# State-space scan and experts on one chip: who makes the second half's B rows and parts, and where projection, tile 0's chain and gelu's table stand

### Which function is being tuned?

```python
# attention-like layer, on the layer-normed x (one batch row: L = 512 tokens, DIM = 128)
xn = _rmsnorm(x, norm_w)
proj = jnp.einsum('bld,pd->blp', xn, x_proj_w)
delta_lo, Bs, Cs = jnp.split(proj, [DT_RANK, DT_RANK + STATE], axis=-1)      # STATE = 64
delta = jax.nn.softplus(jnp.einsum('blr,dr->bld', delta_lo, dt_proj_w) + dt_proj_b)
A = -jnp.exp(A_log)
def step(h, inp):                     # within each chunk of 64 tokens, from h = 0
    dt, bt, ct, xt = inp
    dA = jnp.exp(dt[..., None] * A)
    h = dA * h + dt[..., None] * bt[:, None, :] * xt[..., None]
    y = jnp.einsum('mdn,mn->md', h, ct)
    return (h, y)
...
attn = jnp.einsum('bld,od->blo', y + x * D, out_proj_w)
x = x + _layernorm(attn)
# eight experts, top two, on the layer-normed x
gate = jax.nn.softmax(flat_x @ w_gate.T, axis=-1)
topk_scores, topk_idx = jax.lax.top_k(gate, TOP_K)
cw = (jax.nn.one_hot(topk_idx, N_EXPERTS) * topk_scores[..., None]).sum(axis=1)
h = jax.nn.gelu(jnp.einsum('td,edh->teh', flat_x, W1) + b1, approximate=False)
y = jnp.einsum('teh,ehd->ted', h, W2) + b2
out = jnp.einsum('ted,te->td', y, cw)
x = x + _layernorm(out)
```

### What does the change do?

Seven things are moved. (1) The second half's B rows, made by two ScalarE copies for each of two banks, one per parity of the tokens with the parity as scale, are now made by VectorE as products of the bank, read twice, with the parity, at steps 14 and 16. (2) The second half's B parts are copied into slots by GpSimd, in three pieces at steps 7, 9 and 11, in place of VectorE at step 14. (3) The second half's projections stand ahead of the step loop on TensorE, in place of the end of step 2. (4) C's rows of the first half are loaded ahead of three of the wide C loads. (5) Tile 0's chain stands one step sooner, ahead of the product of its step on VectorE; the second half of its out-projection stands ahead of the term sums of its step on TensorE, and the second take of sums is behind the chain. (6) The experts start at step 35 in place of 36. (7) Gelu's table is loaded ahead of the copy of tile 0's transposed second norm, and the pieces of preparation have new places.

```diff
--- before.py
+++ after.py
@@ -529,9 +529,10 @@
 
             store_c_full()
             store_c(0)
-            for p in range(C_RING):
+            widen_c(0)
+            load_c(0)
+            for p in range(1, C_RING):
                 widen_c(p)
-            load_c(0)
 
             sp.wait_ge(spread_zeroed_act, 1)
             sp.wait_ge(b_rep_ready, 2)
@@ -622,6 +623,18 @@
                 pool.wait_ge(cb_mid_ready, 2)
                 nc.gpsimd.tensor_tensor(cb_part[:, 2, later], cb_rest[:, later], cb_part[:, 1, later], ALU.subtract).then_inc(cb_lo_ready, 1)
 
+            def b_slots_of(n):
+
+                pool.wait_ge(cb_lo_ready, 2)
+                pool.wait_ge(b_turned, 2)
+
+                pool.wait_ge(made_ready, POOL_BEFORE[B_SLOTS_AT[n] + 1])
+                parts = cb_part[STATE:P, :, later].rearrange("p s (q t) -> p q s t", t=BLOCK)
+                many = min(PARTS, SLOTS - n * PARTS)
+                nc.gpsimd.tensor_copy(b_slots[STATE:P, :, n * PARTS:n * PARTS + many, :], parts[:, :, 0:many, :]).then_inc(b_slots_ready, 1)
+
+                pool.wait_ge(b_slots_ready, n + 2)
+
             def step_sizes():
                 pool.wait_ge(soft_ready, 2)
                 pool.wait_ge(soft_pos_ready, 2)
@@ -680,6 +693,9 @@
                     add_term(i)
                 if i == CB_LO_AT:
                     cb_lo()
+                for n, at in enumerate(B_SLOTS_AT):
+                    if i == at:
+                        b_slots_of(n)
                 if i == STEP_SIZES_AT:
                     step_sizes()
                 if i == U_REST_AT:
@@ -744,11 +760,6 @@
 
                 act.wait_ge(b_turned, 2 * h + k + 1)
                 act.wait_ge(pair_masks_ready, 1)
-                if h > 0 and k == 0:
-
-                    act.wait_ge(spread_masked, 2)
-                    for s in range(SPANS):
-                        act.wait_ge(spread_loaded[s], 16 * PAIRS)
                 blocks = slice(k * HBLOCKS // 2, (k + 1) * HBLOCKS // 2)
                 for odd in range(2):
                     last = nc.scalar.activation(b_rep[:, :, blocks, :, odd].rearrange("p k q n -> p q k n"),
@@ -854,9 +865,6 @@
                     u_hi(1)
                 if d == U_MID_AFTER:
                     u_mid(1)
-                if d == B_ROWS_AFTER:
-                    b_rows(1, 0)
-                    b_rows(1, 1)
                 for w in range(HCHUNKS):
                     if d == U_ROWS_AFTER[1][w]:
                         u_rows_of(1, w)
@@ -868,12 +876,11 @@
                 if d == TWICE * GROUP:
 
                     act.wait_ge(delta_ready, 2)
-                if d == FIRST_Z2_AFTER:
-                    turn_z2(0)
                 if d < (GROUPS + TWICE) * GROUP:
                     h, g = divmod(d // GROUP, GROUPS)
                     decays(h, g, d % GROUP, d % GROUP + 1)
             nc.scalar.preload_act_table_set("gelu_and_others")
+            turn_z2(0)
             act.wait_ge(ffn_loaded, 16 * FFN_LOADS)
             def mean(st, j):
                 return st["mv"][:, j, 0:1]
@@ -938,7 +945,7 @@
 
             def turn_b(h):
 
-                pe.wait_ge(b_slots_ready, h + 1)
+                pe.wait_ge(b_slots_ready, 1 + h * len(B_SLOTS_AT))
 
                 pe.wait_ge(cb_rest_ready, h + 1)
                 pe.wait_ge(soft_pos_ready, h + 1)
@@ -1143,18 +1150,19 @@
             turn_u(0, 2)
             show_drive(1)
             turn_u(0, 3)
+            project_dt(1)
+            project(1)
             for i in range(1, LAST):
                 if i + 1 < STEPS:
                     show_drive(i + 1)
+                if i == ATTEND_AT[0] + 1:
+                    attend(0, ATTEND_FIRST, PLANES[0] + 1)
                 if 0 <= i - SUM_LAG < HSTEPS:
                     if i - SUM_LAG == TCHUNKS:
                         clear_sums(1)
                     sum_term(i - SUM_LAG)
                 if i < STEPS and not POOL_MADE[i]:
                     show_c(i)
-                if i == PROJECT_AT:
-                    project_dt(1)
-                    project(1)
                 if i == TURN_B_AT:
                     turn_b(1)
                 for w in range(HCHUNKS):
@@ -1166,7 +1174,7 @@
                 for j in range(TILES):
                     if i == ATTEND_AT[j]:
                         attend(j, 0, min(ATTEND_FIRST, PLANES[j]))
-                    if i == ATTEND_AT[j] + 1:
+                    if i == ATTEND_AT[j] + 1 and j > 0:
                         attend(j, min(ATTEND_FIRST, PLANES[j]), PLANES[j] + 1)
                     if i == Z2_AT[j]:
                         turn_z2(j)
@@ -1269,7 +1277,6 @@
 
                 dve.wait_ge(cb_lo_ready, h + 1)
 
-                wait_for(dve, b_turned, 2 * h)
                 parts = cb_part[STATE:P, :, toks(h)].rearrange("p s (q t) -> p q s t", t=BLOCK)
                 for first in range(0, SLOTS, PARTS):
                     many = min(PARTS, SLOTS - first)
@@ -1293,6 +1300,23 @@
                                                    b_rep[:, 0, blocks, 0:MASKED, :].rearrange("p q n u -> p q (n u)"),
                                                    pair_mask[:, t:t + 1], None, ALU.mult)
                 last.then_inc(spread_masked, 1)
+
+            def b_rows(k):
+
+                dve.wait_ge(b_turned, 2 + k + 1)
+                if k == 0:
+
+                    dve.wait_ge(spread_masked, 2)
+                    for s in range(SPANS):
+                        dve.wait_ge(spread_loaded[s], 16 * PAIRS)
+                blocks = slice(k * HBLOCKS // 2, (k + 1) * HBLOCKS // 2)
+                many = HBLOCKS // 2
+                rows = (prep, misc)[k][:, :].rearrange("p (q k n o) -> p k q n o", k=SPANS, n=SPAN, o=1)
+                which = parity[:, :].rearrange("p (q n u) -> p q n u", q=1, n=1)
+                for s in range(SPANS):
+                    last = nc.vector.tensor_tensor(b_rep[:, s, blocks, :, :], rows[:, s, :, :, :].to_broadcast([P, many, SPAN, 2]),
+                                                   which.to_broadcast([P, many, SPAN, 2]), ALU.mult)
+                last.then_inc(b_rep_ready, 1)
 
             def scan(i):
                 h, g, w = ORDER[i]
@@ -1431,6 +1455,8 @@
             u_lo(0)
             u_repeat(HI, MID)
             u_repeat(MID, LO)
+            nc.vector.tensor_reduce(places[:, :], const["earlier"].rearrange("p (e o) -> p e o", e=EXPERTS), AXIS_X,
+                                    ALU.add).then_inc(places_ready, 1)
             mask_first_span(0)
             scan(0)
             for i in range(1, LAST):
@@ -1438,9 +1464,13 @@
                     scan(i)
                 if i == 1:
                     mask_first_span(1)
-                for j in range(HTILES):
-                    if i == done_at(j) + SUM_LAG:
-                        take_sums(j)
+                if i == STATS_AT[0]:
+                    close_stats(0)
+                if i == MID_AT[0]:
+                    close_mid(0)
+                if i == ENTER_AT[0]:
+                    enter_experts(0)
+                    take_sums(1)
                 for j in range(TILES):
                     for e in range(EXPERTS):
                         if i == add_at(j, e):
@@ -1449,22 +1479,21 @@
                     product(i - 1)
                 if i == CB_REST_AT:
                     cb_rest_of(1)
+                for k in range(2):
+                    if i == B_ROWS_AT[k]:
+                        b_rows(k)
                 if i == SOFT_POS_AT:
                     soft_positive(1)
-                if i == B_SLOTS_AT:
-                    b_slots_of(1)
-                if i == PLACES_AT:
-
-                    nc.vector.tensor_reduce(places[:, :], const["earlier"].rearrange("p (e o) -> p e o", e=EXPERTS), AXIS_X,
-                                            ALU.add).then_inc(places_ready, 1)
                 if i == FOLD_AT:
                     fold_last()
+                if i == done_at(0) + SUM_LAG:
+                    take_sums(0)
                 for j in range(TILES):
-                    if i == STATS_AT[j]:
+                    if i == STATS_AT[j] and j > 0:
                         close_stats(j)
-                    if i == MID_AT[j]:
+                    if i == MID_AT[j] and j > 0:
                         close_mid(j)
-                    if i == ENTER_AT[j]:
+                    if i == ENTER_AT[j] and j > 0:
                         enter_experts(j)
                     if i == LOGITS_AT[j]:
                         gate_logits(j)
@@ -1478,37 +1507,36 @@
 
 
 
-FIRST_B_ROWS_AFTER, TURN_XN_AFTER, PROJECT_AT = (2, 8), 9, 2
-U_ROWS_AFTER = ((4, 8, 9, 12), (48, 51, 57, 61))
-CB_HI_AFTER, SOFT_AFTER, CB_MID_AFTER, U_HI_AFTER, U_MID_AFTER, B_ROWS_AFTER = 25, 17, 28, 32, 38, 46
+FIRST_B_ROWS_AFTER, TURN_XN_AFTER = (2, 8), 9
+U_ROWS_AFTER = ((4, 8, 9, 12), (49, 51, 56, 59))
+CB_HI_AFTER, SOFT_AFTER, CB_MID_AFTER, U_HI_AFTER, U_MID_AFTER = 18, 13, 21, 30, 42
 SKIP_AFTER = 58
 
-TURN_B_AT = 16
```

(32 more changed lines are left out.)

### What does the profiler show before the change?

How to read it: one execution, slowest core, us unless ns; L and a number is a source line. 1 busy time by engine, 2 the same in 40 slices (tenths; PEclk the granted TensorE clock), 3 DMA queues, 4 the chain that set the end, 5 groups by cost and what they waited for, 6 DMA issues and landing times.

```text
span 194.8 us, 3646 instructions; the slowest of 8 cores (190.3 to 194.8 us)
## 1 busy us (share of the span) xinstructions
PE 164.6 (85%) x1231; PEld 134.2 (69%) x1232; DVE 146.2 (75%) x285; ACT 111.5 (57%) x285; POOL 83.1 (43%) x86
## 2 busy tenths in 40 slices
PE   4778279799699999919999799699998999999990
PEld 1434168698589777606778567486786889999980
DVE  6485656999999689899959999978999855323123
ACT  7289918799496999406323233132523558677640
POOL 7900221666435224021935767582775823211001
PEclk9999958999999999975589999658999999999999
DMA  5037524497764497100000000000000000000000
GB/s 87 30 68 175 123 26 97 125 262 155 157 183 138 140 234 194 43 0 2 5 0 0 0 2 3 0 0 0 5 13 0 0 3 0 15 3 0 13 3 15
DMA packets 16139, 11.30 MB, mean 58 GB/s; under 512 B 6888, under 2 KB 12664, under 8 KB 16120
## 3 DMA queue, kind: packets, MB, share of 16 engines
q1 hardware_dynamic: 16120, 11.06, 23.1%
HBM read 9.16 MB, written 0.98 MB: 52 GB/s over the span
## 4 chain that ended last, share of the span: by engine, by line
PE 39%; DVE 14%; issue 12%; ACT 7%; POOL 2%; POOLq 0%; DVEq 0%; ACTq 0%
PE h_bank L1099 9%; PE y_bank L1115 8%; DVE state L1307 5%; ACT decay L783 4%; PE c_rows L1015 4%; DVE term L1322 4%; PE drive L993 4%; PE h_bank L1032 4%; PE y_bank L1032 2%; PE drive L1115 2%; PE drive L1099 2%; PE c_rows L1099 1%; POOL y_acc L672 1%; DVE ffn_acc L1390 1%; ACT u_rows L766 1%
## 5 line engine op out<-in xcount | busy, mean ns | idle before, releaser
L1307 DVE TENSOR_TENSOR_SCAN state<-decay,drive 128x512 f32<-128x512 f32 x64 | 76.9, 1213 | 12.9 <-PE drive L993 11.5
L822 ACT ACTIVATE hidden<-h_bank,late 128x128 f32<-128x128 f32 x96 | 30.5, 363 | 42.8 <-PE h_bank L1099 42.4
L783 ACT ACTIVATE decay<-delta,a_neg 128x252 f32<-128x252 f32 (+1 forms) x88 | 45.4, 600 | 0.5 <-POOL delta L628 0.5
L672 POOL TENSOR_TENSOR y_acc<-y_acc,term 128x512 f32<-128x512 f32 x28 | 35.4, 1269 | 19.6 <-DVE term L1322 19.6
L661 POOL TENSOR_TENSOR term<-state,c_wide 128x512 f32<-128x512 f32 x16 | 20.4, 1276 | 36.2 <-DVE state L1307 36.2
L1099 PE MATMUL h_bank<-z2T,w_up 128*128 128x128 f32 x192 | 35.2, 310 | 0.0
L993 PE MATMUL drive<-b_spread,u_rows 128*128 128x128 bf16 x256 | 27.2, 234 | 8.2 <-DVE state L1307 3.7
L1099 PEld LDWEIGHTS h_bank<-z2T,w_up 128*128 128x128 f32 x192 | 28.0, 210 | 6.1 <-ACT hidden L822 3.5
L1115 PE MATMUL y_bank<-w_down,hidden 128*128 128x128 f32 x192 | 28.4, 296 | 3.9 <-DVE ffn_acc L1390 3.3
L1322 DVE TENSOR_TENSOR term<-state,c_rows 128x512 f32<-128x512 f32 x44 | 29.4, 668 | 1.0 <-PE c_rows L1015 0.8
L993 PEld LDWEIGHTS drive<-b_spread,u_rows 128*128 128x128 bf16 x256 | 20.1, 106 | 13.8 <-DVE state L1307 5.0
(11 more groups left out here) (175 smaller groups left out, 189.0 us busy)
## 6 DMA issues: line engine op xcount, KB each, us to landing
c_wide<-c_full_dram SPq DMA_DIRECT2D x16, 256.0 KB, 4.8
w_up<-in_W SPq DMA_DIRECT2D x8, 256.0 KB
w_down<-in_W SPq DMA_DIRECT2D x8, 256.0 KB
b_spread<-b_rep SPq DMA_DIRECT2D x24, 32.0 KB, 2.3
c_full_dram<-hidden SPq DMA_DIRECT2D x2, 256.0 KB, 3.5
x_in<-in_x SPq DMA_DIRECT2D x2, 128.0 KB, 2.8
out<-z_tok SPq DMA_DIRECT2D x4, 64.0 KB, 1.6
c_parts_dram<-cb_part SPq DMA_DIRECT2D x2, 96.0 KB, 4.1
```

What stands on the lines that cost most here:

```text
L672: nc.gpsimd.tensor_tensor(sums, sums, term_of(i), ALU.add).then_inc(term_added, 1)
L783: nc.scalar.activation(decay[:, slots, :, n, 1:CHUNK], steps.rearrange("p (h w t) -> p h w t", w=HCHUNKS, t=CHUNK)[:, :, :, 1:CHUNK], ACT. ...
L822: nc.scalar.activation(hidden[:, unit % HIDDEN_RING, :], up_bank(unit)[:, 0:P], ACT.Gelu, bias=b_up[:, e, k:k + 1]).then_inc(hidden_ready, 1)
L1307: nc.vector.tensor_tensor_scan(state[:, i % STATE_RING, :], decay[:, decay_slot(h, g), w, :, :].rearrange("p n t -> p (n t)"), drive[i % 2 ...
```

### What were the times without the change?

| | |
|---|---|
| time, median of 3 runs | 197.51 us (196.2 to 197.55) |
| the profiled execution | 196.72 us; span of its slowest core 194.8 us (cores 190.3 to 194.8) |
| TensorE matmul / VectorE / ScalarE / GpSimd busy | 85% / 75% / 57% / 43% of the span |
| scans (L1307), 64 | 76.9 us busy, 1213 ns each |
| products with C on VectorE (L1322), 44 | 29.4 us busy, 668 ns each |
| decays (L783), 88 | 45.4 us busy, 600 ns each |
| experts on TensorE, 128 units (L1099 up, L1115 down) | 35.2 us and 28.4 us busy |
| chain that ended last, by engine | PE 39%, DVE 14%, issue 12%, ACT 7% |

### Did it help?

Faster: a run takes 3.1% less time than it did.

The changed kernel takes 191.27 us (median of 4 runs, 190.07 to 191.57), and the kernel before, in the runs beside it, 197.17 us: a ratio of 0.969, with a 95% interval of 0.963 to 0.976, or 5.9 us less. The forecast was 191.9 us with 189.0 to 195.3 us.

What follows compares the result with a forecast made beforehand. VectorE and TensorE together were taken to pace the first half, TensorE to be busy nearly throughout the second. Terms -2.2 - 0.4 + 0.2 - 2.2 + 0.7 - 1.0 - 0.7 = -5.6 us gave 191.9 us, range 189.0 to 195.3 us.

Steps and rivals of the forecast that it cites:

- The start: Ahead of step 4's scan: projections moved into TensorE's idle stretch gain 2.2 us, C's rows loaded earlier 0.4 us.
- The end of ScalarE's lateness: Middle of first half: ScalarE, rid of B's row copies and its wait for turned B, stops being late; 2.2 us gained.
- The exchange on VectorE: Middle of first half: VectorE swaps 2.40 us of copies for four products of about 0.65 us each; +0.2 us.
- GpSimd's copies: Middle of first half: three larger copies, estimated at 1.9 us each, crowd GpSimd's terms; 0.7 us lost.
- Tile 0's chain and the experts' start: 80 to 90 us: two expert units move into TensorE's gap, about 1.0 us; closing the dip earlier, perhaps 0.7 us.
- the opposite case: Late GpSimd terms, stalling VectorE B rows, low clock over more experts, no middle gain: 199.6 us; slower given 0.04.

### Why was the prediction right, and which of its terms were not?

**The main cause.** The kernel became 5.9 us faster (197.17 to 191.27 us), and its first half became 6.0 us shorter: the scan of step 32, the first of the second half, starts at 71.8 us in place of 77.8 us in the median core. What the second half won, only the faster cores kept. Of the 6.0 us 3.1 are there at step 4 and 0.4 more by step 9: the second half's projections now run in TensorE's idle time, and C's rows are loaded first. The other 2.5 us come from step 9 to step 32. There scans had waited 2.6 us for ScalarE's decays (in six of eight cores 0.2 us at step 20, 1.6 at step 24, 0.8 at step 28); now they wait 0.4 us. ScalarE is no longer late because TensorE turns B, u and z at earlier steps. The exchange of work between VectorE, ScalarE and GpSimd, the headline of the change, gives nothing.

**The start, credited with 2.6 us.** This was right in kind. With the projections alone back in their old place step 32 started at 74.4 us (2.5 us later) and the kernel took 193.09 us. But I had added up two terms of 2.2 and 0.4 us that don't add up, and the one of C's rows was far too small: with only the projections moved, the kernel before stayed at 197.59 us beside 197.97 us, since TensorE waited 1.0 to 2.35 us for C's rows, as it had before. With C's rows loaded sooner as well it took 195.79 us beside 197.73 us, about 1.6 us more of gain, and its step 4 began at 27.2 to 27.9 us on all cores, where it had been 30.8 us.

**The end of ScalarE's lateness, credited with 2.2 us and put down to the exchange.** The lateness was there and its end was worth what I had said: the waits of scans for decays went from 2.6 to 0.4 us. What failed is the step that says how. I had argued that ScalarE is late since it waits 2.88 us for the turned B and then makes two copies of B's rows, and that it has to be rid of them. With both exchanges undone and all places kept, ScalarE made the copies again, and yet step 32 started at 71.1 us, 0.7 us sooner than in the changed kernel, and the time was 190.90 us. This is core 0 of the kernel before around the longest of the waits, and then the same scan in core 0 of the kernel before with the projections and C's load moved:

```profile
61.11 0.59 ACT L766 CAST u_rows<-c_rows 128x512 bf16<-128x512 f32 x1 [1.57 <-PE c_rows L964]
61.59 3.74 ACT L783 ACTIVATE decay<-delta,a_neg 128x504 f32<-128x504 f32 x6
62.52 0.39 PE L993 MATMUL drive<-b_spread,u_rows 128*128 128x128 bf16 x4
64.34 0.39 PE L993 MATMUL drive<-b_spread,u_rows 128*128 128x128 bf16 x4
64.76 1.22 DVE L1307 TENSOR_TENSOR_SCAN state<-decay,drive 128x512 f32<-128x512 f32 x1 [1.61 <-PE drive L993]
```

```profile
63.69 1.22 DVE L1307 TENSOR_TENSOR_SCAN state<-decay,drive 128x512 f32<-128x512 f32 x1 [1.82 <-ACT decay L784]
```

The row of the scan at 64.76 us, step 24, names TensorE's drive, and so invites the reading that TensorE is what is late. But TensorE writes a drive one step ahead: that of step 24 is the one of 62.52 us, whose last matmul ended at 62.91 us, and that of 64.34 us is step 25's. What the scan lacked was the last decay of its group, the fifth of the six, which ended at 64.73 us. The scans of steps 20, 24 and 28 that wait start 31 to 34 ns behind that decay in all eight cores, in the kernel before and with the late turns put back; scans that do wait for their own drive, as at steps 4 and 18, start 92 to 94 ns behind it. In the second row the profile itself names the decay. So it was ScalarE, as the prediction had it; but what held it ahead of these six decays was a turn of u, which TensorE's program had at step 21 and for which ScalarE stood 1.57 us. Its earlier wait for B does not reach step 24, since ScalarE was at that turn 1.57 us too early all the same.

The turns of B, u and z put back to their late steps, with the exchanges undone, made ScalarE stand 0.7 us for B and 1.57 us for u, brought the waits for decays back (0.4, 1.7 and 0.8 us), and made step 32 start at 73.2 us in place of 71.1 us.

**The exchange on VectorE, priced at +0.2 us.** This held: 2.40 us of copies went and 2.56 us of products came. But the 2.40 us were no fixed price: at step 11, with GpSimd idle beside them, the same three copies took 0.83 us on VectorE. Moved to that step they would have been cheaper than the exchange.

**GpSimd's copies, for which 0.7 us was taken off, by an estimate of 1.9 us a copy.** No run shows 1.9 us: they took 0.61 to 0.82 us each, and from step 9 to step 31 no scan of the changed kernel waits for GpSimd. With the slots alone given back to VectorE the kernel took 191.05 us, with runs from 187.35 to 192.70 us.

**Tile 0's chain and the experts' start, credited with 1.7 us.** On a core whose clock comes back early it was about 2 us: with this part undone the fastest core ended at 182.8 to 184.2 us in place of 181.1 to 182.7 us. On the slowest cores, which set the time, it was nothing: undone, the kernel took 191.27 us (a ratio to the kernel before of 0.966 in place of 0.969). This step failed. I had expected the low clock to remain, and it did; but I had not seen that it could last longer. In the changed kernel some cores run steps 40 to 42, with the first down matmuls, in 3.7 to 4.5 us and others in 7.4 us, in one of them with a granted clock of 0.59 from 90 to 100 us; before it was 4.3 to 6.0 us. With eight matmuls of fill in the two idle stretches of 0.9 us in the chain of tile 0 the clock stayed at 1.00 up to 85 us in all eight cores (0.50 to 0.66 from 80 to 85 us without it) and the kernel took 188.57 us.

**Why the sum held.** The terms of the first half came to -3.9 us (-2.2 -0.4 +0.2 -2.2 +0.7) and measured -6.0 us (3.5 for the start in place of 2.6, and 2.5 for steps 9 to 32 in place of 1.3); those of the second half came to -1.7 us and measured about 0 on the slowest cores. The two errors are of opposite sign, and that 191.9 us stood 0.6 us from the measured time is luck. The 199.6 us of the opposite case come out only if tile 0's part gives nothing either, which it didn't say: 197.5 us less 2.6 for the start, plus 0.2, 0.7 and 3 to 4 us, is 198.8 to 199.8 us.

**What stays open.** Why the low clock ends before step 40 in one core and lasts beyond step 42 in another isn't settled. Nor is that stretch all: in the changed kernel core 4 takes 4.5 us for steps 40 to 42 and ends with the slower group, at 187.4 us, with the clock at 0.66 from 115 to 125 and again from 140 to 150 us. The slowest core with the slots back on VectorE takes 4.3 us there and ends at 190.8 us, with a clock of 0.50 from 120 to 135 us. The kernel with the exchanges undone and the turns late has neither at such a length in its profiled execution and takes 188.37 us, though its step 32 is 1.4 us later than the changed kernel's. The turns of B, u and z were moved together, and the earlier splitting of B and C and the load of gelu's table were not undone in any run. The changed kernel's lead over the kernel with the two start parts alone is 4.7 us in the median core at step 32: 0.7 us by step 9, 1.4 us from there to step 15, where that kernel has its slot copies, and 2.6 us from there on. Of these 1.5 us are lost only by its cores whose clock falls behind TensorE's idle time beside the slot copies; that this idle time brings the low clock was not tested by a run.

### What carries over to other kernels?

When a wait names an engine, check that what it names is what the waiting instruction needs: the row of the longest wait named TensorE's drive, but that was the next step's, and what ended just ahead of the scan in every core was ScalarE's last decay. Then read what held the late engine. ScalarE stood for a turn that TensorE's program had at a late step, and moving the turn was the cure; taking work off ScalarE was not needed. When work is moved into an idle stretch, look for the next wait right behind it (here a DMA): one of the two moves was worth 0.4 us by itself, and both together 1.9 us. And when the time is that of the slowest of several cores, price a gain on the slowest core: a part that won 2 us on the fastest core was worth nothing there.

### What did the runs show of the hardware that was not expected?

VectorE's copy of 64 partitions by 768 bf16 elements took 0.355 us with GpSimd idle, and 1.316 us at step 14 of the kernel before, where GpSimd was making a product and then u's low parts. These are the copies in core 0 of the kernel before and then in core 7 of the kernel with the exchanges undone, each with the shortest, median and longest duration in ns:

```profile
L1276 DVE COPY w_down<-cb_part x6: 284/356/1316, 12.9 to 49.9; 64x768 bf16<-64x768 bf16 x4, 64x512 bf16<-64x512 bf16 x2
```

```profile
L1287 DVE COPY w_down<-cb_part x6: 289/352/357, 12.7 to 39.6; 64x768 bf16<-64x768 bf16 x4, 64x512 bf16<-64x512 bf16 x2
```

The Trainium skill, in "SBUF — State Buffer", section "Who interferes with whom", states that VectorE's copies in a two-port mode and GpSimd's instructions take a shared pair of ports as a lock, for a whole instruction. The trace agrees with it as far as it goes: GpSimd's two instructions ran from 47.24 to 48.51 us and from 48.47 to 49.75 us. The three copies ran from 47.77 to 50.17 us and took 0.960, 1.316 and 0.284 us; the third, which started at 49.89 us, behind GpSimd's last, took what it takes with GpSimd idle (0.29 us).

TensorE's granted clock went to its lower level behind idle stretches of only 0.92, 0.98 and 0.38 us within 3.3 us in the changed kernel, and stayed there for about 7 us in core 1 and about 17 us in core 0, which ran the same instructions. Core 0's TensorE was busy for 9.98 us of the 10 from 80 to 90 us.
The Trainium skill, in "TensorE: Matmul & The Clock Gate", section "What's actually happening", states that the low clock is the default and that activity of the engine releases it. The fill agrees with it as far as it put off the fall in all eight cores and kept it away in two; why core 0's clock came back so much later than core 1's no run here shows.
